# Summing three gathered rows per token in PSUM, adding pairs of tiles, one more shared chunk ahead of the expert loop, and stores between the gathers

**Profiler page.** How to read it: one execution, slowest core, us unless ns; L and a number is a source line. 1 busy time by engine, 2 the same in 40 slices (tenths; PEclk the granted TensorE clock), 3 DMA queues, 4 the chain that set the end, 5 groups by cost and what they waited for, 6 DMA issues and landing times. The chain is left out here.

```text
span 1962.9 us, 25470 instructions
## 1 busy us (share of the span) xinstructions
PE 1342.7 (68%) x5905; PEld 924.9 (47%) x5906; DVE 1612.2 (82%) x2863; ACT 807.7 (41%) x1660; POOL 1169.8 (60%) x782
## 2 busy tenths in 40 slices
PE   4557657647566764855656576655579999999792
PEld 2234434424433442543444344444357777777551
DVE  3799999999999999999999999986435555555597
ACT  2736536524534642553464363321123333333232
POOL 0535635637846863873785587574635555555598
PEclk8767679668677876867777685765789999999997
DMA  6102002102301300320230031012965555555576
GB/s 217 64 12 70 27 11 70 39 18 83 99 1 65 108 29 28 103 69 11 80 109 0 35 118 36 24 59 84 379 192 168 163 166 167 162 164 165 209 271 212
DMA packets 114361, 200.48 MB, mean 102 GB/s; under 512 B 17379, under 2 KB 76517, under 8 KB 114277
## 3 DMA queue, kind: packets, MB, share of 16 engines
q1 hardware_dynamic: 93252, 133.41, 22.2%
q0 software_dynamic: 21024, 66.09, 9.4%
HBM read 124.73 MB, written 74.71 MB: 102 GB/s over the span
## 5 line engine op out<-in xcount | busy, mean ns | idle before, releaser
L844 POOL TENSOR_TENSOR dbu<-dtu,bb 128x1024 f32<-128x1024 f32 x256 | 612.3, 2394 | 426.9 <-DVE h L933 425.0
L933 DVE TENSOR_TENSOR_SCAN h<-da_ps,carry,dbu 128x512 f32<-128x512 f32 x512 | 626.7, 1264 | 23.9 <-ACT da_ps L784 22.5
L685 PE MATMUL y_ps<-identity,hc 128*128 128x128 f32 x2048 | 368.3, 339 | 350.8 <-DVE hc L942 350.6
L685 PEld LDWEIGHTS y_ps<-identity,hc 128*128 128x128 f32 x2048 | 301.8, 175 | 517.0 <-DVE hc L942 470.4
L784 ACT ACTIVATE da_ps<-dt,a_neg 128x512 f32<-128x512 f32 x512 | 348.8, 681 | 330.2 <-DVE h L933 328.7
L1367 POOL DMA_INDIRECT results<-g,place x224 | 214.8, 959 | 204.1 <-issue 123.4
L942 DVE TENSOR_TENSOR hc<-h,cb_ps 128x1024 f32<-128x1024 f32 x256 | 306.9, 1199 | 1.2 <-DVE masks L489 0.6
L375 POOL DMA_INDIRECT expert_rows<-x,rows_at x192 | 192.4, 1002 | 78.3 <-issue 43.1
L1263 PE MATMUL ps<-wgu,gT 128*128 x896 | 233.7, 384 | 0.8 <-DVE gT L1482 0.8
L1482 DVE TENSOR_TENSOR gT<-xr,ps 128x128 f32<-128x128 f32 x224 | 64.3, 287 | 124.8 <-ACT xr L1325 122.5
L1263 PEld LDWEIGHTS ps<-wgu,gT 128*128 128x128 f32 x896 | 153.7, 192 | 13.5 <-issue 1.2
(11 more groups left out here) (157 smaller groups left out, 1866.9 us busy)
## 6 DMA issues: line engine op xcount, KB each, us to landing
xg<-expert_rows SPq DMA_DIRECT2D x224, 160.0 KB
bb<-b_rows SPq DMA_DIRECT2D x128, 256.0 KB, 3.3
wgu<-results SPq DMA_DIRECT2D x32, 768.0 KB, 5.0
wgu<-guT_d SPq DMA_DIRECT2D x8, 1024.0 KB
expert_rows<-pads POOLq DMA_DIRECT2D x2, 2560.0 KB
xT<-xT_d SPq DMA_DIRECT2D x8, 512.0 KB, 3.6
xr<-x_d SPq DMA_DIRECT2D x8, 512.0 KB, 4.6
x_rows<-x SPq DMA_DIRECT2D x8, 512.0 KB
```

The source lines that it names most:

```text
L685: mm = pe.matmul(y_ps[:, t, m * P:(m + 1) * P], hc[:, s % 2, m, t * P:(t + 1) * P], ident[:], is_transpose=True, start=(s % NST == 0 and m ...
L844: pool.tensor_tensor(dbu[:, s % 2], dtu[:, MH * half:MH * (half + 1), :], bb[:, n, :].unsqueeze(1).to_broadcast([P, MH, CH]), ALU.mult).th ...
L933: ve.tensor_tensor_scan(h[:, s % HR, m, :], da_ps[:, m, :], dbu[:, s % 2, m, :], carry[:, n, m0 + m:m0 + m + 1], ALU.mult, ALU.add).then_i ...
```

**Timings so far.**

- median time of the runs: 1962.25 us
- span of the profiled execution: 1962.9 us
- first to last gather issue of the final part: 1849.57 to about 1934.9 us
- busy share of the span: VectorE, TensorE, GpSimd, ScalarE: 82%, 68%, 60%, 41%
- GpSimd busy from 1884 to 1904 us: 19.37 of 20 us
- VectorE busy in the same stretch: 19.34 of 20 us
- TensorE busy in the same stretch: 17.41 of 20 us, granted clock 1.00
- DMA in the same stretch: 240 GB/s
- DMA, the slices of the timeline with the first gathers: 418 to 430 GB/s

**Task.**

```python
x = layernorm(x + mamba(x))                       # (4096, 256), fp32
shared = silu(x @ Wg.T) * (x @ Wu.T) @ Wd.T       # shared expert, inner width 256
w, idx = top6(softmax(x @ Wr.T) + bias)           # 6 of 32 experts for each token
y = sum over the 6 experts of  w * expert(x)      # inner width 128
out = layernorm(x + y + shared)
```

**Patch.** The expert loop is unchanged. In the final part the second add on GpSimd is gone; TensorE multiplies each of the three remaining rows by the identity and sums them in PSUM, for two tiles into one bank (`acc_ps`, two banks, which were the second half's banks of the shared expert). VectorE adds one such bank to two tiles of `xall`. From the third chunk on, both halves of a shared chunk use one pair of PSUM banks, and TensorE's order interleaves the sums with the shared expert. `EARLY` goes from 2 to 3. Stores are issued between gathers.

```diff
--- before.py
+++ after.py
@@ -1050,6 +1050,8 @@
 
         ps = ctx.enter_context(nc.psum_tensor("ps", [P, 6, CH], F32))
         gu_ps = ps[:, 0:4].rearrange("p (h a) n -> p h a n", h=HALVES)
+
+        acc_ps = ps[:, 2:4]
         dn_ps = ps[:, 4:6].rearrange("p a n -> p (a n)").rearrange("p (t d) -> p t d", d=D)
 
         tx_ps = px[:, :, 0:D]
@@ -1086,7 +1088,7 @@
         places_done = sem("places_done")
         gathered = [sem(f"gathered{i}") for i in range(GB)]
         thirds = sem("thirds_added")
-        halved = sem("halved")
+        summed = sem("pair_summed")
         added = sem("added")
         ln_step = sem("ln2_step")
         var_done = sem("var2_done")
@@ -1094,7 +1096,7 @@
         pow_done = sem("pow_done")
         out_done = sem("out_done")
         s_out = sem("out_written")
-        EARLY = 2
+        EARLY = 3
         assert NTILE % 8 == 0
         last_q, last_par = NCH - 1, 1
 
@@ -1181,15 +1183,21 @@
             pipeline(sp, step)
             for r in range(YR):
                 sp.wait_ge(y_stored[r], 16 * (NTILE // YR))
+            o_d = out.rearrange("(j p) d -> p j d", p=P)
+
+            def store(g):
+                sp.wait_ge(out_done, GR * (g + 1))
+                sp.dma_start(o_d[:, g * GR:(g + 1) * GR, :], xall[:, g * GR:(g + 1) * GR, :]).then_inc(s_out, 16)
+
             for j in range(NT):
 
-                wait(sp, added, 2 * (j - GB + 1))
+                wait(sp, summed, (j - GB) // 2 + 1)
                 sp.dma_start(gb[:, j % GB], res_d[j * P * TOPK:(j + 1) * P * TOPK].rearrange("(p k) d -> p k d", p=P)
                              ).then_inc(gathered[j % GB], 16)
-            o_d = out.rearrange("(j p) d -> p j d", p=P)
-            for j in range(0, NT, GR):
-                sp.wait_ge(out_done, j + GR)
-                sp.dma_start(o_d[:, j:j + GR, :], xall[:, j:j + GR, :]).then_inc(s_out, 16)
+                if j % GR == GR - 1 and j >= GB + 2 * GR - 1:
+                    store((j + 1 - GB) // GR - 2)
+            for g in range((NT - GB) // GR - 1, NT // GR):
+                store(g)
             sp.wait_ge(s_out, 16 * (NT // GR))
 
         @block.tensor
@@ -1210,20 +1218,26 @@
                         mm = pe.transpose(px[:, k, t * P:(t + 1) * P], xall[:, c * TS + t, k * P:(k + 1) * P], ident[:])
                     mm.then_inc(tr_full, 1)
 
+            def gate_up(c, half, where):
+                for a in range(2):
+                    for k in range(KD):
+                        mm = pe.matmul(gu_ps[:, where, a, :], sgu[:, half, k, a * EI:(a + 1) * EI],
+                                       x1T[:, k, :], start=(k == 0), stop=(k == KD - 1))
+                    mm.then_inc(gu_full, 1)
+
             def shared(c, another):
-
 
                 pe.wait_ge(tr_done, KD * (c + 1))
                 for half in range(HALVES):
 
                     wait(pe, hm_done, HALVES * (c - 1) + half + 1)
-                    for a in range(2):
-                        for k in range(KD):
-                            mm = pe.matmul(gu_ps[:, half, a, :], sgu[:, half, k, a * EI:(a + 1) * EI],
-                                           x1T[:, k, :], start=(k == 0), stop=(k == KD - 1))
-                        mm.then_inc(gu_full, 1)
+                    gate_up(c, half, half)
                 if another:
                     transposed(c + 1)
+                down(c)
+
+            def down(c):
+
                 pe.wait_ge(hm_done, HALVES * (c + 1))
 
                 wait(pe, dn_added, c)
@@ -1279,10 +1293,35 @@
 
             pipeline(pe, step)
 
+            def sum_pair(p):
+
+                wait(pe, added, p - 1)
+                for t in range(2):
+                    j = 2 * p + t
+                    pe.wait_ge(thirds, j + 1)
+                    for k in range(TOPK // 2):
+                        mm = pe.matmul(acc_ps[:, p % 2, t * D:(t + 1) * D], ident[:], gb[:, j % GB, k, :],
+                                       start=(t == 0 and k == 0), stop=(t == 1 and k == TOPK // 2 - 1),
+                                       skip_group_check=True)
+                mm.then_inc(summed, 1)
+
             pe.wait_ge(y_done, NTILE)
             transposed(EARLY)
-            for c in range(EARLY, NCH):
-                shared(c, c + 1 < NCH)
+            for c in range(NCH):
+                sc = c + EARLY
+                sum_pair(2 * c)
+                if c > 0 and sc - 1 < NCH:
+                    down(sc - 1)
+                for half in range(HALVES):
+                    if sc < NCH:
+                        pe.wait_ge(tr_done, KD * (sc + 1))
+
+                        pe.wait_ge(hm_done, HALVES * sc + half)
+                        gate_up(sc, half, 0)
+                    if half == 0:
+                        sum_pair(2 * c + 1)
+                if sc + 1 < NCH:
+                    transposed(sc + 1)
 
         @block.scalar
         def _(act):
@@ -1304,7 +1343,8 @@
                     act.wait_ge(gu_full, 2 * (HALVES * c + half) + 1)
 
                     wait(act, dn_full, c)
-                    act.activation(sg[:, half, :], gu_ps[:, half, 0, :], ACT.Silu).then_inc(sg_done, 1)
+                    act.activation(sg[:, half, :], gu_ps[:, half if c < EARLY else 0, 0, :],
+                                   ACT.Silu).then_inc(sg_done, 1)
                 if another:
                     copies(c + 1)
 
@@ -1336,7 +1376,7 @@
             copies(EARLY)
             done = EARLY
             for g in range(NT // GR):
-                while done < min(GR // TS * (g + 1) + EARLY + 1, NCH):
+                while done < min(GR // TS * (g + 1) + EARLY, NCH):
                     shared(done, done + 1 < NCH)
                     done += 1
                 normalise(g)
@@ -1373,8 +1413,6 @@
                 pool.wait_ge(gathered[j % GB], 16 * (j // GB + 1))
                 pool.tensor_tensor(gb[:, j % GB, 0:TOPK // 2], gb[:, j % GB, 0:TOPK // 2], gb[:, j % GB, TOPK // 2:],
                                    ALU.add).then_inc(thirds, 1)
-                pool.wait_ge(thirds, j + 1)
-                pool.tensor_tensor(gb[:, j % GB, 0], gb[:, j % GB, 0], gb[:, j % GB, 1], ALU.add).then_inc(halved, 1)
                 if j % GR == 2 and j > GR:
                     ln_rstd(j // GR - 1)
             ln_rstd(NT // GR - 1)
@@ -1403,12 +1441,12 @@
                 i = [last_use(("OUT", v)) for v in (0, 1)] if u[0] == "STATS" else last_use(of) if of else None
                 after.vector_task(ve, u, last_q, last_par, i)
 
-            def product(c):
-                for half in range(HALVES):
-                    s = HALVES * c + half
-                    ve.wait_ge(sg_done, s + 1)
-                    ve.wait_ge(gu_full, 2 * s + 2)
-                    ve.tensor_tensor(sg[:, half, :], sg[:, half, :], gu_ps[:, half, 1, :], ALU.mult).then_inc(hm_done, 1)
+            def product(c, half):
+                s = HALVES * c + half
+                ve.wait_ge(sg_done, s + 1)
+                ve.wait_ge(gu_full, 2 * s + 2)
+                ve.tensor_tensor(sg[:, half, :], sg[:, half, :], gu_ps[:, half if c < EARLY else 0, 1, :],
+                                 ALU.mult).then_inc(hm_done, 1)
 
             def add_shared(c):
 
@@ -1454,7 +1492,8 @@
             then(ve.tensor_scalar(beyond[:], beyond[:], tiles, -1.0, ALU.subtract, ALU.subtract))
             then(ve.tensor_scalar(beyond[:], beyond[:], 0.0, float(P), ALU.max, ALU.mult))
             for c in range(EARLY):
-                product(c)
+                for which in range(HALVES):
+                    product(c, which)
                 add_shared(c)
             ve.memset(half, -0.5)
             ve.wait_ge(tab_back, 16)
@@ -1495,28 +1534,33 @@
 
             pipeline(ve, step, peeled=2)
 
-            for j in range(NT):
-
-                if j % TS == 1 and j // TS + EARLY < NCH:
-                    product(j // TS + EARLY)
-                if j % TS == 3 and j // TS + EARLY < NCH:
-                    add_shared(j // TS + EARLY)
-                if j % TS == 0:
-                    ve.wait_ge(dn_added, j // TS + 1)
-                ve.wait_ge(halved, j + 1)
-                for k in (0, 2):
-                    if k > 0:
-                        ve.wait_ge(added, 2 * j + 1)
-                    ve.tensor_tensor(xall[:, j, :], xall[:, j, :], gb[:, j % GB, k, :], ALU.add).then_inc(added, 1)
-                ve.wait_ge(added, 2 * (j + 1))
-                ve.bn_stats(stats[:, j, :], xall[:, j, :]).then_inc(ln_step, 1)
-                ve.wait_ge(ln_step, 2 * j + 1)
-                ve.bn_aggr(mv[:, j, :], stats[:, j, :]).then_inc(ln_step, 1)
-                if j % GR == GR - 1:
-                    g = slice(j + 1 - GR, j + 1)
-                    ve.wait_ge(ln_step, 2 * j + 2)
-                    ve.tensor_scalar(minus[:, g], mv[:, g, 0], -1.0, None, ALU.mult)
-                    ve.tensor_scalar(var[:, g], mv[:, g, 1], LN_EPS, None, ALU.add).then_inc(var_done, 1)
+            def add_pair(p):
```

(26 more changed lines are left out.)

**Predicted.** TensorE was to replace GpSimd as the limit of the final part while shared chunks remain. Start, groups and end summed to about 1976 us, plus 1.5 us ahead of the loop; allowing for overlap, 1974 us was forecast, range 1963 to 1983.

**After the run.** The kernel needs nearly the same time, 0.35% more.

The changed kernel takes 1970.63 us against 1963.63 us for the kernel before (medians of 20 runs each). The ratio is 1.0035, with a 95% interval of 1.0028 to 1.0041: 7 us slower.

A forecast was written before the change was run, and what follows sets the result against it.

The forecast's parts named there:

- Who sets the pace: Final part: GpSimd paces before at 12.8 us a group; after, TensorE becomes the limit at 16.8 us while shared chunks remain.
- The price of a sum: TensorE's identity products in the final part: two instructions and 0.44 us each, 2.7 us a pair, 5.3 us a group.
- The named way to a faster kernel: Final part: single-pass identity products halve a pair's cost; group 14 us, end near 1955 us; chance of faster 0.10.
- The start: Final part: TensorE starts its sums at about 1857.6 us, loses some 2.5 us to low clock; first group takes 13.2 us.
- The groups: Final part: the four groups after the first take 17 us each on TensorE, reaching about 1941 us.
- The end: After the groups: pair 11 ends near 1950 us, GpSimd at about 1965, the span at about 1976.
- Ahead of the loop: Before the expert loop: the third shared chunk adds 11.5 us of work, of which 1.5 us is exposed.
- overlap: Whole forecast: parts may overlap better than the summed terms, so 1974 us was taken.

**Why the prediction was right, and where its terms were off.**

The main cause of the slowdown is TensorE's work in the final part. The change took the second add from GpSimd and most of the adding from VectorE, and gave TensorE 96 fp32 products of 256 columns, 5.2 us for a group of four tiles. TensorE already spent 11.5 of 12.8 us of each group on the shared expert. With the sums a group that has a shared chunk takes 16.4 us, TensorE is busy in all of it at full clock, and GpSimd waits 8.0 us in each from the second on. With two of three rows left out of the sums the kernel took 1953.87 us against 1970.63, and a group 13.2 us: that shows the cause.

From the first transposes of the final part to the end of the span (the tail), the kernel before took 118.5 us and the changed one 123.6. These 5.1 us are most of the 7.0 us between the medians. The other 2 us do not show in the two traces, whose final parts begin at the same time. They fit the third shared chunk ahead of the loop, which cost 2.4 us when it was the only change to the kernel before, but where they lie is not shown.

- **Who sets the pace.** The prediction said that GpSimd did before and that TensorE would after, at 16.8 us a group. Measured: 16.37 us. Adding start-to-start times of rows was enough for it.
- **The price of a sum.** The prediction read from the down products (the shared expert's last ones) that an identity product is two instructions and costs 0.44 us, 2.7 us for a pair of tiles. Measured: 12 instructions and 2.59 us for a pair, 0.43 us for a product. The named way to a faster kernel, a single pass for each product, did not happen. The Trainium skill, FP8 and Floating Point Precision, section TensorE Precision Notes, states that true fp32 takes four passes through the array; an estimate from that, 4 x 256 columns at 2.4 GHz, is 0.427 us, and the trace agrees.
- **The price at which it would have paid.** For that faster kernel the prediction named a group of 14 us on TensorE and said that this is below the old pace; it is not, as the old pace was 12.8 us. The kernel could still have been faster, because only the groups with a shared chunk go at TensorE's pace and those at the end go at GpSimd's, 8.5 us. With two of three rows left out a group took 13.2 us, and the kernel was 9 us faster than the kernel before. On a straight line between 13.24 us a group (1953.87 us) and 16.37 (1970.63), an estimate, the changed kernel equals the old one at about 15 us a group, and 14 us gives 1958 us, not the 1955 named.
- **The start.** It said that the sums would begin at 1857.6 us and lose 2.5 us to a low clock. They began at 1855.5, as soon as GpSimd's add of the first tile was done, and the first pair took 1.75 us more than a later one: after 10.1 us of idle time the granted clock was 0.50, the 1.2 GHz level. Even at full clock the pair had to wait for its second tile, whose add ended at 1857.45, so about 1.0 us of the 1.75 is the clock's (an estimate: 1.3 us of sums behind that add end at 1858.8, and they ended at 1859.8). The prediction's sum put the start of the second group at 1873.3, and it began at 1870.1: 3.2 us too long. With one half of the gate and up products (the shared expert's first ones) moved into that wait, the kernel took 1968.03 us, 2.6 us less.
- **The groups.** It took 17 us for each of the next four. They took 64.6 us together, three of 16.4 and one of 15.5: 3.4 us too much. The fourth is shorter because no chunk follows for which TensorE would make transposes, and the prediction had rounded its own 16.8 up.
- **The end.** It expected the sum of pair 11 (tiles 22 and 23) at about 1950, and 15 us from there to GpSimd's last add, because the deviation of one group holds back the adds of the next. Pair 11 ended at 1943.4 and the last add at 1957.4: 14.0 us. The hold was real; the deviations of the sixth and the seventh group were 8.5 us apart. From there to the end of the span it said 10.4 us and 10.5 were measured.
- **Ahead of the loop.** It expected 1.5 us for the third shared chunk. The kernel before with that chunk alone took 2.4 us more (0.6 to 4.3 by the interval). What the chunk is worth depends on the rest. In the old order it brings nothing, because TensorE does not set the pace there, and its cost is left. In the changed kernel it is worth 6.0 us, since with two chunks ahead the time was 1976.68 us; the tail grew by 8.1 us there, and some 2 us came back ahead of it.
- **The number.** The terms added up to 1976 us, 1977.5 with the part ahead of the loop, and 1974 us were forecast; the measured 1970.6 lies in the range. In the trace the span ends at 1967.9. The sum for the final part is thus 8 us too long: 3.2 in the start, 3.4 in the groups, 1.0 in the end, and the rest rounding. The 3.5 us that the forecast took off for overlap were not worked out from anything; that it came within 3.4 us of the measured time is in part luck.
- **The stores.** The prediction left them out. With all stores behind the gathers the kernel took 1971.59 us, and the tail stayed at 123.6 us.

**What to carry to other kernels.**

Before work moves to an engine that looks idle on average, add it to that engine's start-to-start time per step in the very stretch where it lands: 68% busy over the span was 11.5 of 12.8 us here. Two changes that share an engine are worth another sum than each alone (a shared chunk taken out of the final part cost 2.4 us in the old kernel and brought 6.0 in the new one). And when work is removed from the pacing engine, look for the loop that closes behind it: here GpSimd waited for statistics that waited for TensorE. A stage does not have to stay under its old pace everywhere: count how many groups go at the new pace and how many at the end go faster.

**What the runs showed of the hardware.**

VectorE's add of 512 elements with one input in PSUM took 674 to 689 ns every time. Its add of 256 elements with both inputs in SBUF, in the kernel before, took from 392 to 2035 ns beside GpSimd's adds, and GpSimd's add of 768 elements went from a median of 1982 ns before to 1812 ns after.

One operation of VectorE on 4 elements a partition, the first step of the deviation (L1560), still met GpSimd: it takes 0.17 us in seven of eight groups, but 1.80 us at 1952.34, and ends at 1954.14 with GpSimd's add (1954.12). The chain of waits runs through it, but it cost at most 0.18 us: GpSimd itself was in its add until 1954.12 and began the deviation at 1954.29. The Trainium skill, SBUF — State Buffer, section Who interferes with whom, calls the ports that these two engines share an exclusive lock; the trace agrees for this operation.
